# A graph layer kernel: x loaded by groups, the last chunk's scores made among its products, and the shift chains split and spread

## The diff under test

x is loaded in four parts with adjacency pieces between them, and the first chunk's pieces are taken in the order 1, 2, ..., 7, 0, so that the one whose diagonal is cleared comes last. x_t gets a place of its own in the mask's memory, and its products come after six pieces. ScalarE issues the constants' loads after the first piece has landed. In the last chunk, the mask products come after four pieces, and the scores, maximum, table, levels, parts and flags are made between and under the last four. In the middle stage the table and parts lie in the ring's memory, two chains (not four) stand ahead of the loop, and each later chain is cut in three (`chain_levels`, `chain_shift`, `chain_den`) that stand at tiles 18, 22 and 26 of a chunk, two chunks ahead of its use. In 12 of 32 tiles ScalarE makes two heads' gaps instead of one. The contents of the three chain parts are those of the chain before.

```diff
+def piece_of(n):
+
+
+    c, g = divmod(n, NPIECE)
+    return (c, g) if c else (0, (g + 1) % NPIECE)
...
+X_FIRST, X_NEXT = slice(PIECE, 2 * PIECE), slice(2 * PIECE, 3 * PIECE)
+X_REST = (slice(3 * PIECE, NB), slice(0, PIECE))
+UV_AFTER = 5
+LAST_EARLY = 4
...
         def _(sp):
-            sp.dma_start(x_sb[:, :, :], dram["x"].rearrange("(t p) f -> p t f", p=P)).then_inc(x_ready, 16)
-            load_piece(sp, dram, pieces, loaded, 0, 0)
+            x_rows = dram["x"].rearrange("(t p) f -> p t f", p=P)
+            for n, tiles in enumerate((X_FIRST, X_NEXT)):
+                sp.dma_start(x_sb[:, tiles, :], x_rows[:, tiles, :]).then_inc(x_ready[n], 16)
+                load_piece(sp, dram, pieces, loaded, n)
+            for tiles in X_REST:
+                sp.dma_start(x_sb[:, tiles, :], x_rows[:, tiles, :]).then_inc(x_ready[2], 16)
+            for n in range(2, RING):
+                load_piece(sp, dram, pieces, loaded, n)
             sp.dma_start(x_t, dram["x_t"]).then_inc(x_t_ready, 16)
-            load_piece(sp, dram, pieces, loaded, 0, 1)
-            load_piece(sp, dram, pieces, loaded, 0, 2)
-            for n in range(RING - 2, NPIECES):
-                if n < RING:
-                    sp.wait_ge(uv_done, 1)
-                else:
-                    sp.wait_ge(masked, n - RING + 1)
-                    sp.wait_ge(signed, n - RING + 1)
-                    sp.wait_ge(ns_done, n - RING + 1)
-                load_piece(sp, dram, pieces, loaded, n // NPIECE, n % NPIECE)
+            for n in range(RING, NPIECES):
+                sp.wait_ge(masked, n - RING + 1)
+                sp.wait_ge(signed, n - RING + 1)
+                sp.wait_ge(ns_done, n - RING + 1)
+                load_piece(sp, dram, pieces, loaded, n)
...
+            act.wait_ge(loaded[0], 16)
+            act.dma_start(off_diag[:, :], dram["off_diag"]).then_inc(const_ready, 16)
+            act.dma_start(w_t[:, :, :], dram["gat_W_t"].rearrange("h g f -> g h f")).then_inc(w_ready, 16)
+            act.dma_start(a_sb[:, :, :], dram["gat_a"]).then_inc(w_ready, 16)
+            act.dma_start(ident[:, :], dram["ident"]).then_inc(const_ready, 16)
+            act.dma_start(score[:, :], dram["score"]).then_inc(const_ready, 16)
+            act.dma_start(limits[:, :], dram["limits"]).then_inc(const_ready, 16)
+            act.dma_start(keep["levels"][:, :], dram["levels"]).then_inc(const_ready, 16)
+            for n in range(NPIECES):
+                count_below(n)
+                c, g = divmod(n, NPIECE)
+                if c and g == 0:
+                    ns_take_out(c - 1)
+                if c and g == 2:
+                    pos_take_out(c - 1)
+            pos_take_out(NCHUNK - 1)
+            act.wait_ge(small, 11)
+            nc.scalar.activation(value[:, :, :], dist[:, :, :], ACT.Exp, bias=top_col[:, :]).then_inc(exps, 1)
...
+            for n in range(UV_AFTER):
+                make_mask(n)
             dve.wait_ge(folded, 1)
             nc.vector.tensor_copy(w6[:, :], w6_ps).then_inc(folded_out, 1)
-            for g in range(3):
-                make_mask(0, g)
-
+            make_mask(UV_AFTER)
             dve.wait_ge(uv_done, 1)
...
+            dve.wait_ge(topped, 1)
+            nc.vector.tensor_copy(keep["e_max"][:, :], end_ps[:, NE:2 * NE]).then_inc(e_kept, 1)
+            dve.wait_ge(e_turned, NCHUNK)
+            nc.vector.tensor_copy(keep["e_cols"][:, :, :], e_t_ps[:, 0:NB * NE].rearrange("p (t j) -> p t j", j=NE)
+                                  ).then_inc(e_kept, 1)
+            dve.wait_ge(e_kept, 2)
+            dve.wait_ge(ns_done, NPIECES - NPIECE + LAST_EARLY + 1)
+            dve.wait_ge(signed, NPIECES)
+            e = keep["e_cols"][:, :, 1:NE]
+            top = keep["e_max"][:, 1:NE].unsqueeze(1).broadcast_to([P, NB, HEADS])
+            nc.vector.tensor_tensor(table[:, :, :], offsets, keep["e_max"][:, 1:NE].unsqueeze(2).broadcast_to([P, HEADS, LEVELS]), ALU.add
+                                    ).then_inc(small, 1)
+            nc.vector.tensor_scalar(base[:, :], keep["e_max"][:, 1:NE], TOP - SPAN * (LEVELS + 0.5), None, ALU.add).then_inc(small, 1)
+            nc.vector.memset(top_col[:, :], TOP).then_inc(small, 1)
...
+            halves = [slice(0, NB // 2), slice(NB // 2, NB)]
+            cut(halves[0])
+            cut(halves[1])
+            dve.wait_ge(exps, 1)
+            for s in range(NPART):
+                nc.vector.tensor_copy(value_parts[:, s, :, :], value[:, :, :]).then_inc(small, 1)
+                dve.wait_ge(small, 12 + 2 * s)
+                if s < NPART - 1:
+                    nc.vector.tensor_tensor(value[:, :, :], value[:, :, :], value_parts[:, s, :, :], ALU.subtract).then_inc(small, 1)
+                    dve.wait_ge(small, 13 + 2 * s)
+            dve.wait_ge(parts_made, 2)
+            for tiles in halves:
+                n = tiles.stop - tiles.start
+                for s in range(NPART):
+                    nc.vector.tensor_tensor(parts[:, tiles, s, :, :], one_hot[:, tiles, :, :],
+                                            value_parts[:, s, tiles, :].unsqueeze(3).broadcast_to([P, n, HEADS, LEVELS]), ALU.mult
+                                            ).then_inc(parts_made, 1)
+            nc.vector.tensor_scalar(minus_e[:, :, :], keep["e_cols"][:, :, :], -1.0, None, ALU.mult).then_inc(parts_made, 1)
             dve.wait_ge(totals, 1)
...
+            for n in range(UV_AFTER + 1):
+                if n < 2:
+                    pe.wait_ge(x_ready[n], 16)
+                elif n == 2:
+                    pe.wait_ge(x_ready[2], 16 * len(X_REST))
+                ns_products(n)
+                if n == UV_AFTER - 2:
+                    pe.wait_ge(w_ready, 32)
+                    for h in range(HEADS):
+                        last = nc.tensor.matmul(w6_ps[:, 2 * h:2 * h + 2], w_t[:, h, :], a_sb[:, h, :], start=True, stop=True)
+                    last.then_inc(folded, 1)
             pe.wait_ge(folded_out, 1)
             pe.wait_ge(x_t_ready, 16)
             for t in range(NB):
                 last = nc.tensor.matmul(uv_ps[:, t * NUV:(t + 1) * NUV], x_t[:, t * P:(t + 1) * P], w6[:, :], start=True, stop=True)
             last.then_inc(uv_done, 1)
-            for g in range(1, NPIECE):
-                ns_products(0, g)
+            for n in range(UV_AFTER + 1, NPIECE):
+                ns_products(n)
             pe.wait_ge(const_ready, 80)
             pe.wait_ge(split, 2 * NPART - 1)
+            end = NCHUNK - 1
             for c in range(1, NCHUNK):
-                for g in range(NPIECE):
-                    ns_products(c, g)
+                for g in range(NPIECE if c < end else LAST_EARLY):
+                    ns_products(NPIECE * c + g)
                     if g == 1:
                         pos_products(c - 1)
-                    if g == 3:
+                    if g == (3 if c < end else 2):
                         sum_e(c - 1)
                     if g == 6:
                         turn_e(c - 1)
-            pos_products(NCHUNK - 1)
-            sum_e(NCHUNK - 1)
-            turn_e(NCHUNK - 1)
+            pos_products(end)
+            turn_e(end - 1)
+            ns_products(NPIECE * end + LAST_EARLY)
+            sum_e(end)
+            ns_products(NPIECE * end + LAST_EARLY + 1)
+            turn_e(end)
             pe.wait_ge(filled, 4)
             pe.wait_ge(top_set, 1)
-            nc.tensor.matmul(end_ps[:, NE:2 * NE], wide_ones[:, :], top_diag[:, :], start=True, stop=True)
+            nc.tensor.matmul(end_ps[:, NE:2 * NE], wide_ones[:, :], top_diag[:, :], start=True, stop=True).then_inc(topped, 1)
+            ns_products(NPIECE * end + LAST_EARLY + 2)
             pe.wait_ge(flag_step, 7)
-            nc.tensor.matmul(end_ps[0:1, 1:2], all_held[:, :], ones[0:NE, :], start=True, stop=True)
-            nc.tensor.matmul(end_ps[0:1, 0:1], below[:, :], ones[:, :], start=True, stop=True).then_inc(totals, 1)
+            nc.tensor.matmul(uv_ps[0:1, 1:2], all_held[:, :], ones[0:NE, :], start=True, stop=True)
+            nc.tensor.matmul(uv_ps[0:1, 0:1], below[:, :], ones[:, :], start=True, stop=True).then_inc(totals, 1)
+            ns_products(NPIECE * end + LAST_EARLY + 3)
...
-ON_DVE = 2
 EARLY = 6
+AT_FIRST = 2
+SUMS_SLOT = 1
...
+def on_dve(k):
+
+
+    return 1 if k in (2, 4) or (k >= 12 and k % 2 == 0) else 2
...
+            taken = {1: 5, 10: 6, 15: 7}
             gap(0)
             for n in range(NB * NCHUNK):
+                c, k = divmod(n, NB)
                 if n + 1 < NB * NCHUNK:
                     gap(n + 1)
                 exp(n)
-                if n in among:
-                    among[n]()
+                if n in taken:
+                    take_out(taken[n])
+                if c + AT_FIRST < NCHUNK:
+                    if k == 21:
+                        gap_exps(c + AT_FIRST)
+                    if k == 25:
+                        move_exps_of(c + AT_FIRST)
+                    if k == 30:
```

(29 more changed lines are left out.)

## The computation

```python
def _gat_head(h, node_adj, edge_adj, W, a):
    hW = h @ W
    hp = (node_adj > 0).astype(hW.dtype) @ hW
    hm = (node_adj < 0).astype(hW.dtype) @ hW
    e_plus = leaky_relu(jnp.concatenate([hp, hm], axis=1) @ a, 0.2)[:, 0]
    e_minus = leaky_relu(jnp.concatenate([hm, hp], axis=1) @ a, 0.2)[:, 0]
    att = jnp.where(edge_adj > 0, e_plus[None, :], NEG_INF)
    att = jnp.where(edge_adj < 0, e_minus[None, :], att)
    return softmax(att, axis=1) * edge_adj @ hW

# x: (4096, 128), adj: (4096, 4096), no negative entries, 0.4% filled; diagonal dn taken out: adj_norm
node_support = adj_norm @ x
edge_output  = gru_cell(node_support, x)
edge_support = mean over 3 heads of _gat_head(x, adj_norm, adj_norm, W[i], a[i])
x = layernorm(x + dn * edge_output + dn * gru_cell(edge_support, x))
# second layer: top 350 of tanh(adj * adj) in each row, times a projected x, relu, residual, layernorm
```

## Where the time went without the edit

| what | value |
|---|---|
| median of three runs | 1446.28 us |
| the profiled execution's own time | 1447.29 us |
| its span in the trace | 1443.4 us |
| TensorE busy | 1354.4 us (94%) |
| VectorE busy | 1062.1 us (74%) |
| ScalarE busy | 909.9 us (63%) |
| attention products L1119 | 667.6 us busy, 11.2 us idle before them, released by VectorE |
| node-support products L282 | 231.6 us busy, 6.6 us idle before them, released by GpSimd |
| first products of all, L310 | 8.4 us idle before them, released by the load of gat_a |
| level products L1095 | 58.5 us busy, 9.0 us idle before them, released by VectorE's parts L962 |
| mean granted TensorE clock | 0.971 |

### Profiler output for the unedited kernel

How to read it: one execution, slowest core, us unless ns; L and a number is a source line. 1 busy time by engine, 2 the same in 40 slices (tenths; PEclk the granted TensorE clock), 3 DMA queues, 4 the chain that set the end, 5 groups by cost and what they waited for, 6 DMA issues and landing times. The chain is left out here.

```text
span 1443.4 us, 11276 instructions
## 1 busy us (share of the span) xinstructions
PE 1354.4 (94%) x3652; PEld 618.4 (43%) x3652; DVE 1062.1 (74%) x1312; ACT 909.9 (63%) x952; POOL 46.0 (3%) x68
## 2 busy tenths in 40 slices
PE   5999999888999999999999999999979967999996
PEld 4444444354444444444444444444434433444442
DVE  1334433357789999999999999999928868475773
ACT  2565545305568888887878788787725545465553
POOL 0000000100010000010100100100000000000000
PEclk8999999989999999999999999999989978999998
DMA  6977787215213233242332424222062108888822
GB/s 223 348 267 272 277 286 275 101 7 220 99 65 144 102 116 131 93 155 88 119 129 95 153 88 154 94 96 79 1 250 77 44 4 324 314 294 299 300 98 60
DMA packets 53823, 228.80 MB, mean 159 GB/s; under 512 B 9928, under 2 KB 15752, under 8 KB 36232
## 3 DMA queue, kind: packets, MB, share of 16 engines
q1 hardware_dynamic: 51200, 225.55, 43.9%
q10 hardware_dynamic: 2568, 2.58, 0.5%
HBM read 223.82 MB, written 4.29 MB: 158 GB/s over the span
## 5 line engine op out<-in xcount | busy, mean ns | idle before, releaser
L1119 PE MATMUL t_y_ps<-mask,x_sb 128*128 128x512 f32 x1536 | 667.6, 596 | 11.2 <-DVE mask L1046 11.2
L1119 PEld LDWEIGHTS t_y_ps<-mask,x_sb 128*128 128x128 f32 x1536 | 292.6, 191 | 379.8 <-issue 360.6
L1046 DVE TENSOR_TENSOR mask<-mask 128x1536 f32<-128x1536 f32 x256 | 449.6, 1757 | 0.0
L894 ACT ACTIVATE mask<-mask,ones 128x1536 f32<-128x1536 f32 x256 | 399.3, 1560 | 0.0
L1032 DVE TENSOR_SCALAR mask<-mask,e_cols 128x512 f32<-128x512 f32 x512 | 228.0, 487 | 22.7 <-PE t_y_ps L1119 18.7
L887 ACT ACTIVATE mask<-mask,t_minus_e 128x512 f32<-128x512 f32 x256 | 184.6, 722 | 93.2 <-PE t_y_ps L1119 91.6
L282 PE MATMUL ns_ps<-pieces,x_sb 128*128 128x512 f32 x512 | 231.6, 609 | 6.6 <-POOL pieces L150 6.6
L1686 PE MATMUL p_ff_ps<-mask,p_g_all 128*128 128x512 f32 x512 | 224.0, 598 | 9.1 <-ACT mask L1625 9.1
L167 ACT ACTIVATE signs<-pieces 128x2048 fp8e4<-128x2048 f32 x64 | 122.3, 1911 | 50.3 <-DMA pieces<-in_adj_c 28.7
L282 PEld LDWEIGHTS ns_ps<-pieces,x_sb 128*128 128x128 f32 x512 | 97.6, 194 | 130.6 <-issue 130.5
L1686 PEld LDWEIGHTS p_ff_ps<-mask,p_g_all 128*128 128x128 f32 x512 | 97.7, 192 | 129.6 <-issue 120.4
(11 more groups left out here) (178 smaller groups left out, 632.7 us busy)
## 6 DMA issues: line engine op xcount, KB each, us to landing
pieces<-in_adj_c SPq DMA_DIRECT2D x64, 1024.0 KB, 5.0
mask<-in_adj_c SPq DMA_DIRECT2D x64, 1024.0 KB, 4.9
mask<-in_adj_t SPq DMA_DIRECT2D x32, 2048.0 KB, 8.5
mask<-scratch_shifts SPq DMA_DIRECT2D x8, 1536.0 KB, 7.9
pieces<-in_x_t SPq DMA_DIRECT2D x1, 2048.0 KB, 11.5
scratch_ns_t<-ns_sb ACTq DMA_DIRECT2D x8, 256.0 KB, 5.8
p_g_x_t<-in_x_t SPq DMA_DIRECT2D x8, 256.0 KB, 2.9
p_g_ns_t<-scratch_ns_t SPq DMA_DIRECT2D x8, 256.0 KB, 3.2
```

The lines of the kernel that those rows point to most:

```text
L894: nc.scalar.activation(t, t, ACT.Exp, bias=ones[:, :], scale=-1.0).then_inc(exped, 1)
L1046: nc.vector.tensor_tensor(term(n), term(n), a, ALU.mult).then_inc(terms, 1)
L1119: mm = nc.tensor.matmul(y_ps[c % 2][h][:, :], x_sb[:, k, :], term(n)[:, h, :], start=k == 0, stop=k == NB - 1)
```

## A guess before measuring

TensorE was taken to bound the kernel (94% busy), so the gain must come from its holes: 11.5 + 1.5 + 15 - 2 = 26 us off 1446.28 us, giving 1420 us, range 1408 to 1433 us.

## Measured

Change in run time: -1.6%.

With the change the kernel takes 1420.61 us, the median of four runs (1418.15 to 1423.04 us), against 1444.01 us before (four runs, 1440.57 to 1447.23 us). The ratio is 0.9838, with a 95% interval of 0.9805 to 0.9872: faster by about 1.6%. The profiled execution's span went from 1443.4 to 1419.2 us.

What follows compares the result with a forecast made beforehand.

Steps and rivals of the forecast that it cites:

- the start: Node-support pieces and small products before the turn: TensorE begins near 7 us, not 16.43 us; 11 to 12 us off.
- the later chunks' loss: Attention loop, chunks 1 to 5: chain parts, each near 2 us against a one-tile lead, give back about 2 us.
- the turn: Between the stages, last masks to level products: the level products begin only 1 to 2 us sooner.
- the first chunk: First chunk of the attention loop: holes and slow products behind them; nearly all 15 us go.
- TensorE's holes: Idle gaps of TensorE, from which the whole gain, 26 us, must come.
- moving gaps alone: Attention loop after its first 40 tiles: moving gaps from VectorE to ScalarE gains nothing there by itself.
- six pieces by 30 us: At the start: TensorE does six node-support pieces by 30 us, before the small products, which end by 41 us.
- the wait for the rest of x: At the start: TensorE, begun with an eighth of x and one piece, waits about 2 us.
- The stand for the last mask: At the turn: TensorE stands about 6 us at the last mask's new place, four pieces earlier.
- The other side: Loop: ScalarE's longer tiles and chain waits cost 5 us in each of eight chunks; with a longer mask stall, 1450 us.

## Afterwards

### Why the prediction was right, and where its steps were off

Predicted were 1420 us and a range of 1408 to 1433 us; measured were 1420.61 us. That the two differ by only 0.6 us is luck: the sum came out through terms that were off in both directions (the start 4.8 us too high, the later chunks' loss 2.6 us too low, the turn 1.3 us and the first chunk with the level products ahead of it 4.3 us too low), and what the moved gaps are worth was not seen. It was also counted from 1446.28 us, where the median before came out at 1444.01 us: foreseen were 26 us off, and measured 23.4 us by the medians and 24.2 us by the profiled spans.

The main cause of the measured gain is that the later shift chains were spread over the chunks in three parts, and that VectorE was given room for them by moving 12 of a chunk's 64 VectorE gaps to ScalarE. From the first level product to the last combination of heads the kernel before took 760.2 us and the one with the change 745.6 us. With the gaps moved but the chains whole and early it is 758.8 us; with the chains spread but the gaps left on VectorE, 758.6 us; with the gaps moved and one whole chain in each chunk, 768.7 us. Alone they give 1.4 and 1.6 us, which is no more than single traces differ by (744.3 and 743.6 us in two kernels whose instructions in this stretch are those of the change); both together give 14.6 us of the 24.2 us by which the span fell. Of the rest, 9.4 us lie ahead of the level products.

- **That TensorE's holes are where time can be had, and that moving gaps alone gains nothing in the later chunks.** Right. Before, TensorE was busy 560.0 of 560 us there. With the gaps moved but the chains whole and early, 576.1 us lie between the first and the last combination, against 576.2 us before.
- **The start, 11 to 12 us off.** Mis-sized: it was 6.7 us (first mask products at 60.99 us and not 67.65 us; at 59.96 to 61.52 us in four kernels with the same start). The step that failed is "six pieces by 30 us"; they ended at 35.08 us. The first product did come near 7 us (6.58 us), but the wait for the rest of x and the third piece was 3.41 us and not 2 us (the issue of the last two loads of x held SyncE's queue for 7.52 us, so that the third piece's load was issued only at 10.54 us), the sixth piece cost 1.04 us more, and the first two pieces took 9.31 us at the start where two later ones take 7.11 us. With x loaded whole, all of this gain and 4.2 us more are lost, so the groups of x carry it.
- **The turn between the stages, 1 to 2 us sooner.** The direction was right and the size 2.8 us in the profile (30.7 us before, 27.8 us after, from the landing of the last piece to the first level product), 1.5 to 1.9 us in four other kernels with the same turn. The stand for the last mask was 4.2 us where I said 6 us. With the last chunk's mask products behind all its pieces the turn is 32.7 us: the interleaving takes 3.6 to 4.9 us off. Against that, the level products now wait for all the parts and the flags: they start 6.24 us after the first part is begun, and 2.45 us before.
- **The first chunk of the loop, nearly all of 15 us.** The mechanism was right; the size was 16.6 us, and the stretch of the level products ahead of the loop gave 2.7 us besides. Of these 19.3 us, 2.7 us were only moved, as the next point tells. A hole can cost more than its length. Before, six products behind a hole of 4.88 us took 4.54 us, with a mean granted clock of 0.62 from 353.1 to 357.6 us, so that TensorE ran at 1.2 GHz there for most of the time; six later ones took 2.74 us, at a granted clock of 1.00 (2.4 GHz) from 357.9 to 360.6 us. The Trainium skill, page "TensorE: Matmul & The Clock Gate", section "Part 1: The HAM clock gate (the "warmup" mystery)", says that the default state is throttled and that activity releases it; by that rule the products behind a hole can run slowly, and the trace agrees with 4.54 against 2.74 us. Not every hole did this: with one whole chain in each chunk, products were slow behind three of six holes of about 3 us.
- **About 2 us given back in the later chunks, by chain parts that outlast the lead.** The size was 4.6 us and the reason another. Stalls are gone (0.3 us in the whole loop). Five chunks now hold a pair of small turns on TensorE (about 0.54 us a pair, 2.7 us in all) that stood ahead of the first combination. The last combination ran in 4.54 us instead of 2.84 us, behind a hole of 2.05 us in both; this is not the change's doing, since four of the five other kernels built from it took 2.84 us.
- **The other side, ScalarE holding TensorE up by 5 us a chunk.** It didn't come: in 561 us of the loop ScalarE was busy 502.9 us (90%) and TensorE all 561.

What the prediction didn't see is how close VectorE was to its limit. It was busy 97.7% of the loop before, which leaves about 2 us in a chunk for a chain of some 4.3 us. The gaps moved to ScalarE were not a detail beside the chains: with them back on VectorE the kernel took 1437.94 us. The Trainium skill, page "Perfetto Trace Analysis", section "Identifying the Most-Contended Engine", calls the occupancy of VectorE a fair measure of how close it is to its roofline; this case agrees: six chains of 4.3 us less six chunks' spare of 2 us are 13.8 us, an estimate from these rows, and with the gaps back on VectorE the stretch from the first level product to the last combination was 13.0 us longer (758.6 against 745.6 us).

### What to carry to other kernels

Before small work is moved into a steady loop, compare its time with the spare of the engine that takes it, per period (2 us against 4.3 us here), and move as much off that engine first. Then cut it so that no part is longer than the lead of the finished tiles (some 3 us here, an estimate: a whole chain held VectorE for 6.1 us and TensorE stood for 2.9 us). The same chain in three parts left 0.3 us of holes, in one part 17.7 us. When a load is split so that an engine starts sooner, the saving at the first product (9.85 us here) is not that at the end of the stage (6.7 us).

### What the runs showed that I had not expected

- Two changes that are worth 1.4 and 1.6 us alone, over the level products and the loop, were worth 14.6 us together.
- Cutting a chain without changing its content was worth about 24 us of the time (1444.83 against 1420.61 us), as much as the whole change.
- A load that was moved behind the first piece to keep the queues free (gat_a) did no harm beside early products, but made a hole of 2.52 us when the products started at 13.85 us, and the 16 records behind it took 9.92 us instead of 7.11 us.
- One of the four steps in which GpSimd clears the last piece's diagonal can take much longer than the others. It took 3.53 us before, 3.82 us with the last mask products behind all pieces and 1.20 us with the change, where a step without VectorE's mask making beside it takes 0.45 us. In each of these traces it ended 0.3 us after VectorE had finished the two masks that it was making at the time (269.71 and 270.02 us, 262.08 and 262.39 us, 259.61 and 259.93 us). That the one holds up the other was not tried by itself.
- TensorE's timeline is not the same at the start of each run: with the same first instructions the small products took 10.69 us with the change and 8.47 to 8.96 us in four other kernels, so that differences of 1 us between single traces mean nothing.
